# More constant products in TensorE's opening, the first mean moved ahead of a normalization, and the first expert's W1 in two transfers

**Profile.** One profiled execution on the slowest core, in us unless ns is written; L12 is line 12 of the kernel. 1 busy time (PEld: TensorE's weight loads), 2 busy tenths in 40 slices (PEclk: granted clock), 3 DMA queues, 4 the chain that ended last, 5 costly groups with the idle time before them and its releaser, 6 DMA issues.

```text
span 187.3 us, 3945 instructions
## 1 busy us (share of the span) xinstructions
PE 178.1 (95%) x1193; PEld 161.2 (86%) x1193; DVE 140.0 (75%) x485; ACT 120.9 (65%) x231; POOL 129.3 (69%) x125
## 2 busy tenths in 40 slices
PE   7599999999999999899999999999999999999971
PEld 7479699989998989688999999999999989999961
DVE  3589749779977584651385778689897979979994
ACT  0363899999999999989997664675835053330120
POOL 1503339924853855984279999988988897999842
PEclk9855999999999999999999999999999999999997
DMA  5537334356014105612204230403200000030244
GB/s 135 173 100 216 106 98 141 117 171 213 13 58 139 31 0 138 221 29 70 69 19 129 67 112 11 133 0 114 61 0 0 2 3 0 0 115 0 73 136 127
DMA packets 23436, 15.64 MB, mean 84 GB/s; under 512 B 1712, under 2 KB 20944, under 8 KB 23416
## 3 DMA queue, kind: packets, MB, share of 16 engines
q1 hardware_dynamic: 22768, 15.04, 27.5%
q10 hardware_dynamic: 648, 0.37, 0.7%
HBM read 13.17 MB, written 2.10 MB: 82 GB/s over the span
## 4 chain that ended last, share of the span: by engine, by line
PE 79%; DVE 8%; DMA 6%; SPq 3%; issue 2%; ACT 1%; DVEq 0%; ACTq 0%
PE bank L1451 28%; PE bank L1287 8%; PE bank L1289 8%; PE bank L1288 8%; PE bank L1459 6%; PE bank L1494 5%; PE bank L1358 3%; DMA Y<-table_lag 3%; PE bank L1339 2%; DMA x_all<-in_L_attn_x 2%; PE bank L1510 2%; PE bank L1546 2%; DVE xn L1264 1%; PE bank L1406 1%; PE bank L1400 1%
## 5 line engine op out<-in xcount | busy, mean ns | idle before, releaser
L1451 PE MATMUL bank<-w_s,h_ring 128*128 128x128 f32 x512 | 65.3, 275 | 0.0
L1451 PEld LDWEIGHTS bank<-w_s,h_ring 128*128 128x128 f32 x512 | 63.1, 192 | 2.4
L648 ACT ACTIVATE h_ring<-bank,b_sel 128x512 f32<-128x512 f32 x64 | 43.6, 689 | 29.7 <-PE bank L1289 28.3
L1287 PE MATMUL bank<-xT_hi,w_hi 128*128 128x512 f32 x64 | 30.3, 474 | 0.2 <-ACT h_ring L648 0.2
L1289 PE MATMUL bank<-xT_hi,w_lo 128*128 128x512 f32 x64 | 25.2, 394 | 0.0
L1288 PE MATMUL bank<-xT_lo,w_hi 128*128 128x512 f32 x64 | 25.1, 391 | 0.0
L786 POOL TENSOR_TENSOR w_lo<-w_raw,w_hi 128x512 fp32r<-128x512 f32 x15 | 19.3, 1284 | 8.3 <-ACT w_hi L616 8.3
L1089 DVE TENSOR_TENSOR prod<-bank,Qre 128x512 f32<-128x512 f32 x24 | 16.5, 688 | 8.6 <-POOL Y L815 7.3
L815 POOL TENSOR_TENSOR Y<-prod 128x512 f32<-128x512 f32 x16 | 20.1, 1280 | 0.6
L1092 DVE TENSOR_TENSOR prod<-bank,Qim 128x512 f32<-128x512 f32 x24 | 16.3, 680 | 0.0
L1459 PE MATMUL bank<-fold,fwd_sb 128*128 128x256 f32 x64 | 16.1, 379 | 0.0
(11 more groups left out here) (186 smaller groups left out, 370.2 us busy)
## 6 DMA issues: line engine op xcount, KB each, us to landing
w_raw<-in_L_ffn_W SPq DMA_DIRECT2D x16, 256.0 KB, 2.6
w_s<-in_L_ffn_W SPq DMA_DIRECT2D x16, 256.0 KB, 3.0
x_all<-in_L_attn_x SPq DMA_DIRECT2D x7, 256.0 KB, 4.4
out_dram<-x_all SPq DMA_DIRECT2D x7, 256.0 KB, 2.3
b_in_sb<-in_L_ffn_b SPq DMA_DIRECT2D x16, 64.0 KB, 3.0
Y<-table_lag SPq DMA_DIRECT2D x1, 512.0 KB, 6.0
fwd_sb<-table_fwd SPq DMA_DIRECT2D x1, 256.0 KB, 3.5
inv_sb<-table_inv SPq DMA_DIRECT2D x1, 256.0 KB, 4.1
```

Of the source, the lines that this page charges most:

```text
L648: nc.scalar.activation(h_ring[:, n % NH], H_PS[n % 2][:], ACT.Gelu, bias=b1_sel[:, i, c:c + 1]).then_inc(h_done, 1)
L1287: nc.tensor.matmul(out_ps_ap, w_hi, m_hi, start=True, stop=False)
L1451: last = nc.tensor.matmul(OUT_PS[b % 2][:, tok], h_ring[:, n % NH, tok], w2_s[:, i % NW2, c], start=(n % HT == 0 and t == 0), stop=(n % HT ...
```

**Starting point.**

| | us |
|---|---|
| median of 3 executions | 188.64 |
| lowest and highest of them | 187.92 and 188.88 |
| the profiled execution, own time | 189.1 |
| its span in the trace | 187.3 |
| between the two | 1.8 |
| PE busy | 178.1 (95% of the span) |
| DVE, ACT, POOL busy | 140.0, 120.9, 129.3 |

**Reference program.**

```
xn  = layernorm(x)
# branch 1: long convolution over the 512 positions of each of the 8 batches
uv  = silu(xn @ uv_w);  u, v = split(uv)            # 128 + 128 columns
a   = filter made by a small position MLP (3 layers of 32, layernorm + silu in each)
s   = (u * irfft(rfft(a) * rfft(v))) @ o_w
# branch 2: experts; the two experts of a batch are chosen from the mean of its xn
rw  = softmax(xn.mean(axis=1) @ Wr + br)            # 8 x 8: one row of 8 experts per batch
tk_w, tk_i = top_k(rw, 2);  tk_w = softmax(tk_w)
h   = gelu(xn @ W1[e] + b1[e])                      # 128 -> 512, for the two chosen e
y   = sum_e w_e * (h @ W2[e] + b2[e]) + xn          # 512 -> 128
g   = silu(layernorm(y) * gamma + beta)
out = x + s * g
```

**Patch.** Five tables, one more product before the first expert, a split transfer.

The change has three parts in code and one that goes with them.

- 23 constant products take the place of 16. The new places are: one between the one-column products and the router product, three between the router product and the first transposes, one between `pv` 0 and `h` 0, one between `h` 3 and `h` 4, and one between the first layer product of the position MLP and the second group's router product. `WARM_FIRST` goes from 15 to 20.
- `mean0` on DVE stands before `xnm` 0, not behind it.
- In `fetch_first` the first expert's W1 is fetched in two halves of 256 columns (128 KB each), the second half with a semaphore of its own (`w1_rest`), for which ACT waits before the third of its four quarters.
- All five tables are written anew: `tx` 1 goes behind `pu` 0, and neighbours are exchanged in many places.

```diff
-WARM_FIRST = 15
+WARM_FIRST = 20
...
 DVE_AT = {
-    "xnm": [3, None, 19, 23, 34, 41, 43, 49],
-    "mean0": [4],
+    "mean0": [3],
+    "xnm": [4, None, 18, 23, 34, 41, 44, 49],
...
 PE_AT = {
-    "warm": [0, 1, 2, 3, 4, 5, 6, 8, 9, 10, 15, 16, 17, 19, 20, 26],
+    "warm": [0, 1, 2, 3, 4, 5, 6, 8, 9, 10, 12, 14, 15, 16, 19, 20, 21, 23, 24, 28, 31, 34, 37],
...
+        w1_rest = sem("w1_rest")
...
                 for j in range(TOPK):
                     e.append(sp.value_load(idx[0:1, 0, j:j + 1], min_val=0, max_val=E - 1))
-                    sp.dma_start(w1_raw[:, j, :], W1[bass.ds(e[j], 1), :, :]
-                                 .rearrange("e d f -> d (e f)")).then_inc(w1_in[j], 16)
+                    w1 = W1[bass.ds(e[j], 1), :, :].rearrange("e d f -> d (e f)")
+                    if j == 0:
+
+                        sp.dma_start(w1_raw[:, j, 0:F // 2], w1[:, 0:F // 2]).then_inc(w1_in[j], 16)
+                        sp.dma_start(w1_raw[:, j, F // 2:], w1[:, F // 2:]).then_inc(w1_rest, 16)
+                    else:
+                        sp.dma_start(w1_raw[:, j, :], w1).then_inc(w1_in[j], 16)
...
                     for c in range(FC):
                         col = slice(c * P, (c + 1) * P)
+                        if c == FC // 2:
+                            act_e.wait_ge(w1_rest, 16)
                         nc.scalar.activation(w1_hi[:, 0, col], w1_raw[:, 0, col],
                                              ACT.Copy).then_inc(w1_hi_done, 1)
```

More of the change, by code:

```diff
@@ L42 @@
 LAST_GATE = "halves"
-WARM_FIRST = 15
+WARM_FIRST = 20
 SP_AT = {
-    "x": [0, 2, 5, 6, 9, 10, 11, 14],
+    "x": [0, 2, 5, 6, 9, 10, 11, 17],
     "wr": [1],
@@ L50 @@
     "first": [7],
-    "b2": [8, 15, 27, 29, 35, 38, 40, 46],
-    "w1": [None, None, 12, 13, 20, 22, 24, 25, 30, 33, 37, 41, 42, 44, 47, 50],
+    "b2": [8, 13, 26, 27, 34, 38, 40, 46],
+    "w1": [None, None, 12, 14, 22, 23, 24, 25, 30, 33, 37, 42, 43, 45, 47, 50],
+    "tables": [15],
     "gate": [16],
-    "w2": [None, None, 17, 18, 19, 23, 26, 28, 31, 34, 39, 43, 45, 48, 49, 51],
-    "tables": [21],
+    "w2": [None, None, 18, 19, 20, 21, 28, 29, 31, 35, 39, 41, 44, 48, 49, 51],
     "lag": [32],
@@ L62 @@
     "uvw": [0],
-    "xhi": [1, 5, 18, 25, 36, 48, 55, 61],
+    "xhi": [1, 5, 18, 25, 36, 46, 55, 61],
     "xnm": [None, 2],
     "ex": [3, 31, 96],
[L66 to L70, removed]
[3 rows of a table removed]
+    "w1": [4, 6, 22, 28, 47, 49, 62, 74, 78, 105, 111, 115, 127, 135, 138, 144],
+    "gelu": [7, 8, 10, 17, 19, 20, 23, 24, 32, 34, 37, 38, 42, 45, 48, 51, 53, 56, 58, 60, 63, 64, 68, 69, 82,
+        85, 87, 88, 91, 94, 98, 103, 104, 107, 109, 112, 114, 116, 117, 120, 122, 123, 125, 129, 132, 134, 136,
+        137, 140, 141, 143, 146, 149, 152, 154, 155, 158, 159, 160, 162, 163, 166, 167, 168],
+    "gap": [9, 33, 100],
[3 rows of a table added]
     "square": [15, 41, 59, 70],
-    "b2": [27, 52, 75, 88, 102, 108, 129, 130],
-    "tanh": [29, 54, 66, 77],
-    "gate": [50, 74, 90, 122, 142, 153, 165],
+    "b2": [26, 52, 73, 90, 102, 108, 128, 130],
+    "tanh": [30, 54, 66, 77],
+    "gate": [50, 75, 93, 124, 142, 153, 165],
     "phi": [81],
@@ L80 @@
     "re": [89, 97],
[L81 to L85, removed]
+    "im": [92, 101],
+    "v1": [99, 110, 121, 131, 145, 150, 157, 164],
+    "odd": [139, 151, 156, 161, 169, 170, 172],
+    "lodd": [171, 174],
+    "lgate": [173, 175],
 }
@@ L91 @@
     "uvw": [4],
-    "lo": [None, 5, 12, 17, 21, 23, 28, 34, 38, 42, 45, 51, 54, 61, 65, 69],
-    "fold": [8, 20, 26, 27, 31, 32, 35, 36],
+    "lo": [None, 5, 12, 17, 21, 23, 28, 32, 38, 42, 45, 51, 54, 61, 65, 67],
+    "fold": [8, 19, 26, 27, 29, 33, 35, 36],
     "wc": [10],
-    "lroot": [11, 19, 24, 29],
-    "xb": [14, 22, 30, 37, 39, 49, 59, 75],
-    "yroot": [18, 25, 33, 44, 55, 63, 72],
[3 rows of a table removed]
-    "res": [74, 76, 82, 83, 84, 85, 86],
-    "lyroot": [80, 81],
+    "lroot": [11, 20, 24, 30],
+    "xb": [14, 22, 31, 37, 39, 49, 59, 76],
+    "yroot": [18, 25, 34, 44, 56, 63, 72],
[3 rows of a table added]
+    "res": [74, 75, 81, 83, 84, 85, 86],
+    "lyroot": [80, 82],
 }
@@ L106 @@
     "wrc": [1],
-    "xs": [None, 2, 13, 18, 22, 25, 26, 37],
-    "xnm": [3, None, 19, 23, 34, 41, 43, 49],
-    "mean0": [4],
+    "xs": [None, 2, 13, 19, 21, 25, 26, 37],
+    "mean0": [3],
+    "xnm": [4, None, 18, 23, 34, 41, 44, 49],
     "rank": [5, 20, 32, 63],
@@ L112 @@
     "xlo": [7, 16, 24, 27, 38, 47, 53, 57],
-    "shift": [8, 33, 73],
-    "b1t": [9],
-    "pick": [10, 30, 46, 65],
+    "b1t": [8],
+    "shift": [9, 33, 72],
+    "pick": [10, 30, 42, 65],
     "share": [11, 35, 75],
@@ L120 @@
     "mix": [17, 36, 76],
-    "eps": [21, 44, 56, 64],
+    "eps": [22, 45, 56, 64],
     "spread": [28, 48, 58, 66],
@@ L125 @@
     "lsilu": [40, 52, 62, 68],
-    "ys": [42, 55, 70, 81, 91, 103, 118],
-    "aff": [45, 60, 72, 85, 95, 105, 120],
[6 rows of a table removed]
+    "ys": [43, 55, 70, 81, 91, 103, 118],
+    "aff": [46, 60, 73, 85, 95, 105, 120],
[6 rows of a table added]
     "ow": [98],
[1 row of a table removed]
[1 row of a table added]
     "lo7": [130, 131],
@@ L139 @@
     "leo": [144, 145],
-    "luc": [146, 149],
+    "luc": [146, 150],
     "lg": [148, 152],
-    "lsg": [150, 153],
+    "lsg": [149, 153],
     "lres": [151, 154],
@@ L145 @@
 PE_AT = {
-    "warm": [0, 1, 2, 3, 4, 5, 6, 8, 9, 10, 15, 16, 17, 19, 20, 26],
+    "warm": [0, 1, 2, 3, 4, 5, 6, 8, 9, 10, 12, 14, 15, 16, 19, 20, 21, 23, 24, 28, 31, 34, 37],
     "wr": [7],
     "mean0": [11],
[L149 to L152, removed]
[6 rows of a table removed]
[L159 to L173, removed]
+    "logits": [13, 38, 56, 103],
+    "tx": [17, 26, 44, 50, 61, 75, 84, 90],
+    "b1t": [18],
+    "rows": [22],
[6 rows of a table added]
+    "out": [41, 43, 45, 47, 52, 54, 57, 62, 66, 67, 68, 71, 77, 79, 80, 83, 86, 93, 95, 98, 101, 108, 109, 112,
+        121, 123, 127, 130, 135, 136, 139, 142, 143, 147, 148, 151, 155, 156, 157, 163, 165, 169, 170, 171,
+        174, 177, 181, 182, 184, 186, 187, 194, 195, 196, 199, 201, 206, 208, 212, 216, 220, 221, 222, 223],
+    "lv": [42, 72, 92, 107],
+    "lr": [55, 82, 97, 111],
+    "phi": [115],
+    "cs": [118],
+    "f1": [119, 140, 153, 164, 183, 189, 200, 211],
+    "f0": [124, 144, 158, 166, 178, 192, 203, 215],
+    "re": [125, 131],
+    "im": [128, 134],
+    "back": [160, 185, 198, 205, 218, 225, 229],
+    "s": [193, 213, 224, 226, 228, 230, 232],
+    "lback": [227, 231],
+    "ls": [233, 234],
 }
```

**After the run.** Faster: a run takes 1.0% less time than it did.

| | before | changed |
|---|---|---|
| median of 4 executions each, us | 188.50 | 187.94 |
| lowest and highest | 187.92 and 188.88 | 186.00 and 191.14 |
| ratio without the slowest executions, 95% interval | | 0.9896 [0.9851, 0.9941] |
| profiled execution, own time and span | 189.1 and 187.3 | 189.37 and 187.5 |

A forecast was written before the change was run, and what follows sets the result against it. PE's fixed list of work bounds the kernel: its start at `h` 0, its length, and a tail. 0.12 + 0.22 = +0.34 on 188.64 gave 189.0, called "same"; eight-in-ten range 185.3 to 190.2.

The forecast's parts named there:

- +0.34 at `h` 0: Start of PE's list at the first expert matmul: 0.12 for late transposes plus 0.22 for the product in front.
- router product 0.80 sooner: Opening on PE: with the mean started at 7.44, the router product goes from 8.67 to 7.65, 1.02 sooner.
- transposes 0.61 later: Opening on PE: first transposes at 9.33 to 9.4 instead of 9.12, 0.25 later.
- the product in front of `h` 0: Constant product before the first expert matmul, with no wait to lie in: 0.22 at 2.4 GHz, 0.41 if the clock is low.
- the bound that the prediction had set for the reordering: Other tables' reordering: 0, bounds -0.5 and +0.5; all of PE's missing 0.54 between 70 and 80 given back or repeated.
- if the clock rises where it did, about 18.0: Opening: clock levels stay where they were, so of the 0.25 delay 0.12 remains; chance 0.50.
- The rival of 0.20: Opening: clock does not fall or rises early; lower quarters bind, `h` 0 at 14.7, -3.3, 185.3; chance 0.20.
- the prediction's other rival: Opening: clock back a stage sooner, by about 14.5; -1.2, giving 187.4; chance 0.15.
- The slower rival: Opening: clock back a stage later, `tx` 1 amid the projections, `h` 0 about 18.7; +1.5, 190.1; chance 0.10.
- The three products behind the router product: Before the first transposes: 1.23 at the lower clock, making the transposes 0.25 later after the mean's gain.
- The split: First W1 in two transfers: worth nothing as long as PE's own list sets `h` 0.
- `h` 4 was released by gelu 2: Constant product before `h` 4 lies in PE's wait for gelu 2, 0.58 on the weight loads: costs nothing.

The follow-up runs named there:

- wait_filled: Changed kernel with three more constant products in PE's wait for the mean, four instead of one; 0.9804, five executions of 184.85 to 185.54 and one of 191.95.
- before_eight_in_wait: Kernel before, mean not moved, with eight constant products added in PE's wait for the mean; 0.9853, six executions of 184.84 to 187.02.
- filled_no_three: `wait_filled` without the three constant products behind the router product; 0.986, five executions of 185.07 to 186.85 and one of 191.05.
- filled_whole_w1: `wait_filled` with the first W1 in one transfer of 256 KB; 0.9845 from 185.18, 185.36 and 185.72; three others at 188.36, 188.62 and 191.72.
- mean_alone: Kernel before with DVE's mean moved ahead of the first normalization, nothing else; 0.9993, twelve executions from 187.0 to 189.1.
- mean_three_products: `mean_alone` plus three constant products between router product and transposes; 0.9848, three of 185.7 to 186.1, one of 188.3, four of 189.2 to 190.4.
- order_only: Changed kernel without its seven new constant products, so new tables, mean and split alone; 0.9972, twelve executions from 187.3 to 190.1.
- whole_w1: Changed kernel with the first W1 in one transfer as before; one execution of 185.94, five of 189.4 to 190.4, no ratio.
- again_two: Changed kernel unchanged, run a third time; 0.99, eleven executions from 185.25 to 191.08.

**Why the prediction was right in its sum and wrong in its case.**

**Where it was right, in part by luck.** For an execution with the clock of before, the sum came out near. It said +0.34 at `h` 0; the profiled execution has +0.52, and its own time is 189.37 against 189.1, +0.27. The late start of the one-column products (+0.46) reached `h` 0 only in part, since the wait for the mean took up half of it (the mean ran 0.22 later than forecast). The terms: router product 0.80 sooner (8.67 to 7.87, forecast 1.02); transposes 0.61 later (9.73 against 9.12, forecast 0.25), of which about 0.2 is the later input, the mean having run at 7.67 and not at 7.45, and another 0.2 the price of the three products, 1.42 where the prediction took 1.23 from the weight loads; the product in front of `h` 0 took 0.15 (18.42 to 18.57, forecast 0.22). `h` 4 followed at 22.18, +0.51, and the span grew by 0.2 only, while PE's missing 0.54 between 70 and 80 us was gone: the bound that the prediction had set for the reordering, used in part. So `h` 0 was later than forecast and the rest of the list shorter, and the near agreement of +0.34 and +0.27 is two misses that cancel. The forecast of the median, 189.0, is a time that no execution of the 23 took: there is none between 187.97 and 189.36.

**The step that failed** is "if the clock rises where it did, about 18.0", taken as the likeliest case with 0.50, and the argument behind it: "the products before the idle are still of one column, and they stood in the stretch after which it fell". What the runs showed in its place: with more products there, the clock often does not fall, or by its mean is low for less time. The rival of 0.20, that it does not fall, is what `wait_filled`, `before_eight_in_wait`, `filled_no_three` and `filled_whole_w1` show in their traces (1.00 from 7.80 to 17.90, at the quick pace, with the same eight one-column products ahead). It forecast 185.3 with `h` 0 at 14.7; measured were `h` 0 at 13.98 in `wait_filled` and 185.1 to 187.0 in 10 of 23 executions of the changed kernel. No profile of the changed kernel itself fell on an early execution; what its early ones are rests on their times and their mean granted clock over the span. Four of them (185.13 to 186.01) have 0.993 to 1.00, as the four traces without a fall have (0.991 to 1.00), though this mean can hide a slow start (see the last section). The other six (186.00 to 186.95) have 0.985 or 0.986, between those and the 0.967 of the two profiled executions of 189.4 and 190.1. The 0.967 means 6.2 us of clock lost in 187.4: half of a low stretch of 10.2, and 1.1 at the end of the span. The 0.986 means 2.6 lost in 184.5, of which 0 to 1.1 at the end, so a low stretch of 3 to 5 us. That is an estimate, and no trace shows one, but by it these six are the prediction's other rival, the clock back a stage sooner, which had 0.15 and 187.4. The two rivals together had 0.35.

**The mechanism of the rival of 0.20** was right in the clock and not in what binds behind it. It said that not PE but the lower quarters would set `h` 0. In the four traces PE stands in no wait in front of `h` 0; its own list still sets the start, with the quarters ready just in time. The quarters came 0.7 us sooner than the rival had them, because the transposes that DVE's chain stands behind were quicker too, at 8.84 and 0.66 long against 9.12 and 1.09, so that they began at 13.62 and not at 14.34.

**What was mis-weighed** beside it: the prediction had one trace and took its clock for the kernel's. That clock was not the only one there either: of the 56 executions of the kernel before, 33 have a mean clock of 0.967 to 0.971 (188.4 to 189.9), eight 0.974 to 0.977 (187.2 to 188.4) and 15 0.993 to 1.00 (187.9 to 189.3). It read the spread of 0.96 us before as a rise at different jobs and let it widen the cases, but it did not ask what that means for a change to PE's work just there: that the median could come from two kinds of execution, three to four us apart. The sum of 189.4 for the profiled execution is the time of one kind (189.4 to 190.1, seven of 23).

**The slower rival**, the clock back a stage later with `tx` 1 in the middle, did not come about as described. The Trainium skill, TensorE: Matmul & The Clock Gate, Part 4: PE-mode transpose, says that transposes do not count as busy for the clock the way products do. Here the profiled executions of before and after both have 0.50 up to 17.90 and 1.00 from 18.05, with `tx` 1 at 14.41 in the one and at 16.27 in the other; the rule did not decide it. A slower kind exists all the same (four of 23, at 190.9 to 191.1, beyond the range's 190.2), by another mechanism: in the one such execution that was profiled the clock stays low from the start to 20 us, and the three products behind the router product take 0.47 each (8.87 to 10.29), where they take 0.26 in `wait_filled` (8.06 to 8.84). The kernel before has not shown times above 189.9.

**The other parts.** The mean's step alone is worth nothing measurable (`mean_alone`): what it gave PE, PE lost again to the normalization. The three products behind the router product, which the prediction charged with 0.25, brought early executions by themselves (`mean_three_products`, three of eight). They lie where PE had waited for the normalization; that this is why is not shown, since no trace of an early execution with them alone was taken. The split was worth nothing that the runs could tell, as the prediction said. That `h` 4 was released by gelu 2 did not hold in the profiled execution (22.18 with no idle on it): the product in front of it had filled that wait.

**A version that beats both** is `wait_filled`, 0.980 against the kernel before, median 185.43 against 188.87 beside it. The kernel before with eight products is at 0.985 and took at most 187.02 in six, where `wait_filled` had one of 191.95. With all six counted, the mean is 185.8 for the eight products and 186.4 for `wait_filled`; which of the two is better over many executions, these runs can't tell.

**What stays open.** What makes one execution of the same program early and the next late. It is not an edit: the same kernel gives both on the same chip. And which property of the added work does it: the runs show that early executions come with more products in front of the transposes, not why. With none added no execution was early, of 56 before and of 12 each in `mean_alone` and `order_only`; none of 12 was with one; 3 of 8 with three; with four 3 of 7 in the kernel before, 10 of 23 in the changed one and 1 of 6 in `whole_w1`. With the wait for the mean filled it was 18 of 24: 5 of 6 in `wait_filled`, 3 in `filled_whole_w1`, 5 in `filled_no_three`, and 5 in `before_eight_in_wait`, whose sixth took 187.02. Of the other five, three took 191.0 to 192.0 and two 188.4 and 188.6; what happened in these no trace shows.

**What to carry to other kernels.**

A wait of TensorE of one or two us in a kernel's opening may not be free: look at the granted clock behind it, and try to fill the wait to its end with products that nobody reads before moving anything on other engines. Count the executions that get slower by it too, here three of 24. Where the clock has two levels, forecast a time for each and a share of executions for each, and compare distributions, not a median of four. A ratio that leaves out the slowest executions hides those that the change itself makes slow. A sum that is right for one profiled execution says nothing about how often that execution occurs.

**What the runs showed of the hardware.**

The first rise differs between executions while the program is the same up to there. In `wait_filled` three products take 0.91 at 4.23; in `order_only` they take 1.63 at 4.47, the pace is the quick one from the one-column products at 6.96 (1.03 for eight), and the fall comes later too (the window 7.80 to 10.60 has a clock of 0.79); in `again_two` the pace is slow up to 20.2.

The Trainium skill, TensorE: Matmul & The Clock Gate, Part 1: The HAM clock gate, says that the activity monitor runs freely, not from the kernel's start, so that the first slow matmuls vary in number between runs. These traces agree: the same three products took 0.91 in one execution and 1.63 in another. It also calls the penalty of the ramp under 1% of a typical kernel's span; here executions of one kernel went from 185.13 to 191.14, 3.2%, and the profiled one of the slowest kind (190.93) is one whose clock had not risen before 20 us.

The PEclk column can mislead at the start. These are windows of `again_two`:

```profile
4.40:7.70 3.30, 3.30 (x17) 3.28 (x16) 2.02 (x15) 1.79 (x3) 1.39 (x2) 1.00 0.96 271
7.80:10.60 2.80, 2.80 (x14) 2.80 (x15) 2.45 (x15) 0.00 (x0) 1.71 (x3) 1.00 0.02 6
```

They say 1.00, while the timeline of the same stretch shows three products in 1.42 us (8.87 to 10.29), 0.47 each, and eight one-column passes 1.85 long where they are 1.03 elsewhere. The mean clock of such an execution, 0.996, is as high as that of a quick one, 0.995 in `wait_filled`, and two executions of the changed kernel at 189.4 and 189.7 have 0.993 and 0.992. Where clock and pace differ, the pace of a job that is known from elsewhere decides.
